# A graph network kernel: scan inputs left in PSUM, and a first stage with all steps of a group in one turn

## What was changed

Four things. The mask of the backward scans (`ended`) is written in place into the PSUM bank that it came from, and the scan reads it there; the matmul that refills the bank waits for the scan (`spread_out`) where it waited for the mask. In the conv stage ScalarE's sigmoid factor and the product go to PSUM, and the scan reads the product there. In the first stage the lags are smaller, the two matmuls of a tile (204 and 8 columns) are one of 212 columns, the row search has two pairs of banks in turn, and the subtraction of the two ends is another VectorE operation with the same result. In the setup the row indices are computed ahead of the search table.

```diff
-        w_edge0 = mem(top, "w_edge0", [P, 2 * H])
-        w_chain = mem(top, "w_chain", [D, L - 1, ROW])
+        w_first = mem(top, "w_first", [P, FIRST_W])          # FIRST_W = 3 * 68 + 8
+        w_chain = w_first[0:D, 0:CHAIN_W].rearrange("p (l w) -> p l w", w=ROW)
+        w_edge0 = w_first[:, CHAIN_W:FIRST_W]
...
-            ROWS_CONVERTED, KEEP_READY, INDICES_READY, WEIGHTS_SUMMED = 1, 2, 18, 46
+            ROWS_CONVERTED, KEEP_READY, INDICES_READY, WEIGHTS_SUMMED = 1, 2, 8, 46
...
+            pair_of = lambda k: 6 if k % 2 else 2
...
-                pipelined(sp, ((0, load_gates), (2, save_mid), (1, save_x), (4, save), (0, load)), slots=SLOTS)
+                pipelined(sp, ((0, load_gates), (0, load), (1, save_x), (1, save_mid), (2, save)), slots=SLOTS)
...
-                    v.tensor_tensor(edge[:, bass.ds(k * TPG, TPG), 0:D], norm[:, h, :, 0], norm[:, h, :, 1], ALU.subtract).then_inc(subtracted, 1)
+                    v.scalar_tensor_tensor(out=edge[:, bass.ds(k * TPG, TPG), 0:D], in0=norm[:, h, :, 0], scalar=1.0, in1=norm[:, h, :, 1],
+                                           op0=ALU.mult, op1=ALU.subtract).then_inc(subtracted, 1)
...
-                pipelined(v, ((3, normalize), (2, variance), (2, look_up), (1, center), (1, mark_reached), (1, gate_tables)), slots=SLOTS)
+                pipelined(v, ((1, center), (0, mark_reached), (1, variance), (1, normalize), (1, look_up), (1, gate_tables)), slots=SLOTS)
...
-                pipelined(s_, ((2, scales), (3, take), (4, edge_out), (1, squares)), slots=SLOTS)
+                pipelined(s_, ((1, squares), (1, scales), (2, edge_out), (1, take)), slots=SLOTS)
...
                     for t in range(TPG):
-                        mine = norm_t[:, t * P:(t + 1) * P]
-                        width = (L - 1) * ROW
-                        t_.matmul(bank[4 + t // 2][:, (t % 2) * width:(t % 2 + 1) * width], mine[0:D], w_chain[:].rearrange("p l w -> p (l w)"),
-                                  start=True, stop=True)
-                        last = t_.matmul(bank[5][:, 2 * width + t * 2 * H:2 * width + (t + 1) * 2 * H], mine, w_edge0[:], start=True, stop=True)
+                        last = t_.matmul(bank[4 + t // 2][:, (t % 2) * FIRST_W:(t % 2 + 1) * FIRST_W], norm_t[:, t * P:(t + 1) * P], w_first[:],
+                                         start=True, stop=True)
...
-                    t_.wait_ge(looked_up, at(k, back=1))
+                    t_.wait_ge(looked_up, at(k, back=2))
                     for t in range(TPG):
-                        to = bank[6 + t // 2][:, (t % 2) * (P + 2):(t % 2 + 1) * (P + 2)]
+                        to = bank[pair_of(k) + t // 2][:, (t % 2) * (P + 2):(t % 2 + 1) * (P + 2)]
...
-                pipelined(t_, ((3, transposes), (4, edges), (1, search), (1, gate_ends)), slots=SLOTS)
+                pipelined(t_, ((1, transposes), (0, search), (1, edges), (1, gate_ends)), slots=SLOTS)
...
                     def weights(k, g, s, turn):
-                        t_.wait_ge(ended_ready, at(k, back=2))
+                        t_.wait_ge(spread_out, at(k, back=2))
...
-                        v.scalar_tensor_tensor(out=ended[:, s % 2], in0=keep[:, s % 2], scalar=0.0, in1=bank[s % 2][0:D],
+                        v.scalar_tensor_tensor(out=bank[s % 2][0:D], in0=keep[:, s % 2], scalar=0.0, in1=bank[s % 2][0:D],
                                                op0=ALU.is_equal, op1=ALU.mult).then_inc(ended_ready, 1)
...
-                        v.tensor_tensor_scan(out=h_new[:, s % 2, ::-1], data0=keep[:, s % 2, ::-1], data1=ended[:, s % 2, ::-1],
+                        v.tensor_tensor_scan(out=h_new[:, s % 2, ::-1], data0=keep[:, s % 2, ::-1], data1=bank[s % 2][0:D, ::-1],
                                              initial=h_new[:, 1 - s % 2, 0:1], op0=ALU.mult, op1=ALU.add).then_inc(spread_out, 1)
... (the last gather stage likewise)
-                    s_.activation(gate[D:P, s % 2], soft[0:D, s], ACT.Exp, scale=-1.0).then_inc(gate_ready, 1)
+                    s_.activation(bank[4 + s % 2][D:P], soft[0:D, s], ACT.Exp, scale=-1.0).then_inc(gate_ready, 1)
...
-                    v.tensor_tensor(gate[0:D, s % 2], gate[D:P, s % 2], soft[D:P, s], ALU.mult).then_inc(message_ready, 1)
+                    v.tensor_tensor(bank[4 + s % 2][0:D], bank[4 + s % 2][D:P], soft[D:P, s], ALU.mult).then_inc(message_ready, 1)
...
-                    v.tensor_tensor_scan(out=wide[0:D, bass.ds(g * GE + 1, GE)], data0=keep[:, s], data1=gate[0:D, s % 2],
+                    v.tensor_tensor_scan(out=wide[0:D, bass.ds(g * GE + 1, GE)], data0=keep[:, s], data1=bank[4 + s % 2][0:D],
                                          initial=wide[0:D, bass.ds(g * GE, 1)], op0=ALU.mult, op1=ALU.add).then_inc(summed, 1)
```

More of the change, by code:

```diff
@@ L34 @@
 EDGE_W = D + 2 * H
+CHAIN_W = (L - 1) * ROW
+FIRST_W = CHAIN_W + 2 * H
 HALF = 98
@@ L318, in _ @@
                 link(v.tensor_copy(ahead_f[:], ahead_i[:]))
+                v.wait_ge(pe_step, 1)
+                link(v.tensor_copy(src_f[:], bank[0][:, 0:TILES]))
+                link(v.tensor_copy(dst_f[:], bank[1][:, 0:TILES]))
+                link(v.tensor_copy(src_row[:], src_f[:]))
+                link(v.tensor_scalar(tmp_f[:], dst_f[:], float(N - 1), None, ALU.min))
+                link(v.tensor_copy(dst_row[:], tmp_f[:]))
+                assert count[0] == INDICES_READY
+                link(v.tensor_tensor(last_f[:], dst_f[:], bank[2][:, 0:TILES], ALU.not_equal))
                 link(v.memset(steps_f[:], 1.0))
@@ L328, in _ @@
                 link(v.tensor_copy(limit[:], rows_f[0:HALF, 1, :, P - 1]))
[L329 to L336, removed]
                 link(v.tensor_scalar(tmp_f[:], dst_f[:], float(-FAR), None, ALU.add))
@@ L352, in _ @@
                 link(v.memset(w_row[:], 0.0))
-                link(v.memset(w_edge0[:], 0.0))
+                link(v.memset(w_first[:], 0.0))
                 eye = ident[0:D, 0:D].unsqueeze(1).broadcast_to([D, L, D])
@@ L395, in _ @@
                 t.wait_ge(ident_ready, 1)
-                t.wait_ge(dve_step, 3)
+                t.wait_ge(dve_step, ROWS_CONVERTED)
                 for n, src_rows in enumerate((0, 1, 3)):
@@ L546, in look_up @@
                     tiles = bass.ds(k * TPG, TPG)
-                    found = banks[:, 6:8, 0:2 * (P + 2)].rearrange("p b (t q) -> p b t q", q=P + 2)
+                    found = banks[:, pair_of(k):pair_of(k) + 2, 0:2 * (P + 2)].rearrange("p b (t q) -> p b t q", q=P + 2)
                     mine = src_f[:, tiles].rearrange("p (b t) -> p b t", b=2).unsqueeze(3).broadcast_to([P, 2, 2, P + 1])
@@ L584, in gate_tables @@
                         for n in range(2):
-                            link(v.tensor_copy(carry_in[:, n], bank[n + 1][0:1, 0:Q]))
+                            link(v.tensor_copy(carry_in[:, n], bank[1][0:1, n * Q:(n + 1) * Q]))
                         v.tensor_scalar(carry_in[:, 2:4], carry_in[:, 0:2], -1.0, BIG, ALU.add, ALU.mult)
-                pipelined(v, ((3, normalize), (2, variance), (2, look_up), (1, center), (1, mark_reached), (1, gate_tables)), slots=SLOTS)
+                pipelined(v, ((1, center), (0, mark_reached), (1, variance), (1, normalize), (1, look_up), (1, gate_tables)), slots=SLOTS)
             @block.scalar
@@ L616, in edge_out @@
                     s_.wait_ge(chain_saved, k * (16 * (L - 1)) + 16)
+                    made = banks[:, 4:6, 0:2 * FIRST_W].rearrange("p b (t w) -> p b t w", t=2)
                     for n in range(2):
                         last = s_.activation(chain_rows[:, :, 2 * n:2 * n + 2].rearrange("p l t w -> p t l w"),
-                                             bank[4 + n][:, 0:2 * (L - 1) * ROW].rearrange("p (t l w) -> p t l w", t=2, w=ROW), ACT.Copy)
+                                             made[:, n, :, 0:CHAIN_W].rearrange("p t (l w) -> p t l w", w=ROW), ACT.Copy)
                     last.then_inc(rows_ready, 1)
-                    both = bank[5][:, 2 * (L - 1) * ROW:2 * (L - 1) * ROW + TPG * 2 * H].rearrange("p (t e) -> p t e", e=2 * H)
-                    s_.activation(edge[:, tiles, D:ROW], both[:, :, 0:H], ACT.Copy)
-                    s_.activation(self_logit[:, tiles], both[:, :, H:], ACT.Copy).then_inc(logits_ready, 1)
-                pipelined(s_, ((2, scales), (3, take), (4, edge_out), (1, squares)), slots=SLOTS)
+                    s_.activation(edge[:, tiles, D:ROW].rearrange("p (b t) h -> p b t h", b=2), made[:, :, :, CHAIN_W:CHAIN_W + H], ACT.Copy)
+                    s_.activation(self_logit[:, tiles].rearrange("p (b t) h -> p b t h", b=2), made[:, :, :, CHAIN_W + H:], ACT.Copy).then_inc(logits_ready, 1)
+                pipelined(s_, ((1, squares), (1, scales), (2, edge_out), (1, take)), slots=SLOTS)
             @block.tensor
@@ L664, in gate_ends @@
                         for n in range(2):
```

(11 more changed lines are left out.)

## The program it belongs to

```python
# x [50000, 64], src and dst [25000] (dst sorted), edge_attr [25000, 64]
def gat_layer(h, src_e, dst_e, W, al, ar, b):      # 4 heads, 4 layers
    fs = (h @ W).reshape(N, H, D)
    e = leaky_relu(einsum(fs, al)[src_e] + einsum(fs, ar)[dst_e], 0.2)
    alpha = softmax of e over the edges of each dst (self loops included)
    return segment_sum(alpha * fs[src_e], dst_e, N).sum over heads + b
x = x + gat(relu(layernorm(x)))
h = relu(layernorm(x))
total = batch_norm(concat(h[src], h[dst], edge_attr) @ W_full + b_full)
filter, core = split(total)
update = segment_sum(sigmoid(filter) * softplus(core), dst, N)
out = x + softplus(h + batch_norm(update))
```

## Baseline

| what | us |
|---|---|
| time, median of 3 runs (3091.41 to 3760.55) | 3116.09 |
| the profiled execution: time / span | 3100.39 / 3098.5 |
| PE busy / DVE busy | 2303.9 / 2165.0 |
| ACT busy / POOL busy | 1258.2 / 1434.6 |
| PE granted clock, mean of the span | 0.835 |
| first stage, mean of one gather (L198, src / dst rows) | 1.010 / 0.986 |
| spread stages, mean of one gather (L1030) | 1.021 |
| last gather stage, mean of one gather (L1262) | 1.049 |
| conv stage, mean of one scatter (L1516) | 1.116 |
| backward scan in the spread (L1116) / forward scan (L912), mean | 1.271 / 1.273 |

### Profiler output for the unedited kernel

One profiled execution on the slowest core, in us unless ns is written; L12 is line 12 of the kernel. 1 busy time (PEld: TensorE's weight loads), 2 busy tenths in 40 slices (PEclk: granted clock), 3 DMA queues, 4 the chain that ended last, 5 costly groups with the idle time before them and its releaser, 6 DMA issues. The chain is left out here.

```text
span 3098.5 us, 38691 instructions
## 1 busy us (share of the span) xinstructions
PE 2303.9 (74%) x11090; PEld 1533.5 (49%) x11090; DVE 2165.0 (70%) x3732; ACT 1258.2 (41%) x2648; POOL 1434.6 (46%) x1405
## 2 busy tenths in 40 slices
PE   1998888599899389888749988839989982110675
PEld 1766566355576245466425556425546551000565
DVE  4766666577776577677467778557879877665698
ACT  0333323244332134333124433214436657664687
POOL 5777777100577400277700067730037774777000
PEclk9999999999865589877569977659989996555898
DMA  2444343011354101255201145302223331222464
GB/s 65 118 122 108 109 111 109 23 46 48 98 129 96 20 31 47 59 134 129 43 13 48 45 111 136 78 17 65 77 77 88 78 74 40 66 70 68 162 200 139
DMA packets 336334, 255.28 MB, mean 82 GB/s; under 512 B 175728, under 2 KB 284591, under 8 KB 336106
## 3 DMA queue, kind: packets, MB, share of 16 engines
q1 hardware_dynamic: 292222, 204.02, 22.2%
q0 software_dynamic: 43904, 48.80, 7.7%
HBM read 132.22 MB, written 124.48 MB: 83 GB/s over the span
## 5 line engine op out<-in xcount | busy, mean ns | idle before, releaser
L1030 POOL DMA_INDIRECT edge<-table,row_of_source x588 | 600.4, 1021 | 830.8 <-POOLq L819 652.5
L912 DVE TENSOR_TENSOR_SCAN wide<-keep,wide,banks 64x512 f32<-64x512 uint8 x196 | 249.5, 1273 | 187.7 <-issue 161.2
L968 PE MATMUL banks<-scaled_t,w_heads 128*64 128x512 f32 x784 | 380.1, 607 | 0.0
L1262 POOL DMA_INDIRECT edge<-table,row_of_x x196 | 205.7, 1049 | 299.0 <-POOLq L819 238.3
L946 ACT ACTIVATE ring<-wide 128x512 f32<-128x512 f32 x196 | 123.6, 631 | 424.5 <-DVE wide L912 424.5
L1170 ACT ACTIVATE wide<-h_new 64x512 f32<-64x512 f32 x147 | 92.6, 630 | 471.1 <-DVE h_new L1116 471.1
L1078 PEld LDWEIGHTS banks<-w_edge_full,wide 128*128 128x128 f32 x1176 | 216.7, 275 | 130.0 <-issue 113.2
L1078 PE MATMUL banks<-w_edge_full,wide 128*128 128x72 f32 x1176 | 224.6, 357 | 64.7 <-DVE self_logit L1126 63.3
L975 PEld LDWEIGHTS banks<-w_row,ring 128*128 128x128 f32 x1568 | 189.9, 191 | 161.0 <-issue 149.3
L1516 POOL DMA_INDIRECT node_rows<-rows_conv,scatter_row x196 | 218.7, 1116 | 91.2 <-issue 58.5
L1071 PE MATMUL banks<-wide,w_row 128*64 128x512 f32 x294 | 237.3, 904 | 19.3 <-DVEq L1103 10.1
(11 more groups left out here) (303 smaller groups left out, 4669.6 us busy)
## 6 DMA issues: line engine op xcount, KB each, us to landing
node_rows<-x_out SPq DMA_DIRECT2D x97, 256.0 KB, 3.0
wide<-node_rows SPq DMA_DIRECT2D x48, 512.0 KB, 3.7
table<-chain_rows SPq DMA_DIRECT2D x147, 136.0 KB
table<-rows SPq DMA_DIRECT2D x147, 136.0 KB, 2.2
nodes<-in_x_dram SPq DMA_DIRECT2D x97, 128.0 KB
table<-x_out SPq DMA_DIRECT2D x97, 128.0 KB, 2.5
out_dram<-n_soft SPq DMA_DIRECT2D x48, 256.0 KB, 2.1
sources<-src_pad SPq DMA_DIRECT2D x49, 196.0 KB
```

The lines of the kernel that those rows point to most:

```text
L912: v.tensor_tensor_scan(out=wide[0:D, bass.ds(g * GE + 1, GE)], data0=keep[:, s], data1=bank[2 + s][0:D], initial=wide[0:D, bass.ds(g * GE, ...
L968: last = t_.matmul(bank[2 + s][0:D], w_heads[:, l, pair], scaled_t[:, s, pair], start=pair == 0, stop=pair == 1)
L1030: pool.indirect_dma_start(out=edge[:, at_tile], out_offset=None, in_=tables[l], in_offset=bass.IndirectOffsetOnAxis(ap=row_of_source[:, at ...
L1262: pool.indirect_dma_start(out=edge[:, tile, 0:D], out_offset=None, in_=tables[l], in_offset=bass.IndirectOffsetOnAxis(ap=row_of_x1[:, tile ...
```

## Timing with the edit

Change in run time: -3.2%.

The changed kernel takes 3008.9 us (median of 4, 3005.5 to 3012.5). Beside runs of the kernel before on the same chips the ratio is 0.968 [0.962, 0.975]; a run of the kernel before that took 3760.6 us, in a slower state, is left out of it. The profiled execution took 3011.4 us with a span of 3009.5 us, where the one of before had 3098.5 us: 89 us less.

A forecast was written before the change was run, and what follows sets the result against it. GpSimd, issuing row gathers and scatters back to back, was taken as the bound. Terms of 56 + 15 + 1 = 72 us from 3116 gave 3044 us, stated as 3035 us given a run at 3091; range 2975 to 3090.

The forecast's parts named there:

- conv term: Conv stage: product and scan with one operand in PSUM get back 18 of the scatters' 27 us excess.
- strongest rival: Backward scan holds GpSimd up for its state or byte mask, not its second operand; about 3100 us; within 2% 0.31.
- this step: Gathers: excess over 0.95 us read as VectorE holding GpSimd up when both operands come from SBUF.
- spread term: Spread stages: 28 of the gathers' 45 us excess come back, since TensorE sets the pace of part of the groups.
- last gather term: Last gather stage: 10 of the gathers' 20 us excess come back, since VectorE is nearly full.
- First stage: First stage: stays bound by GpSimd, nothing per group; drain shortens from 32.6 to about 17 us, 15 us back.
- forecast's rival: First stage: the in-turn wait for the mid store stretches it; part of the about 3100 us case, within 2% 0.31.
- Setup: Setup: earlier row indices give about 1 us, since VectorE's weights end that block at the same time.
- later release of the mask's bank: Mask's PSUM bank: its later release costs nothing, as the scan two groups back is long done.

## Afterwards

### Why the prediction was right

The forecast was a gain of 72 us: 28 in the spread stages, 10 in the last gather stage, 18 in the conv stage, 15 in the first stage and 1 in the setup. It was taken from a time of 3116 us and then lowered by 9 us, as another run of before lay at 3091 us, to 3035 us. The kernel took 3009 us, and between the profiled executions lie 89 us. By stage they are 43.2, 16.4, 8.6, 19.3 and 2.3 us (and 0.7 us the other way): the mechanism held, and every term was off. The conv term was 9 us too large and the others together 27 us too small; that these offset each other in part was luck.

**Main cause: the scans no longer hold GpSimd up.** In the spread, last gather and conv stages GpSimd issues indirect DMAs back to back and sets the length of the stage. A VectorE instruction with both input streams in SBUF holds up an indirect DMA that begins while it runs. The backward scan did so to the spread gathers, 43.0 us in 146 meetings; with one stream in PSUM 144 meetings cost 0.5 us, and the spread stages became 43.2 us shorter. With the PSUM part of the change alone the kernel's span fell by 69.0 us of the 89 (ratio of the times 0.980). And in one kernel with mixed places the gathers took 1.031 us where the scan read SBUF though the mask was written to PSUM, and 0.953 us where the scan read PSUM though the mask was written to SBUF. So it is what the scan reads. The forecast's strongest rival was that the scan does it by its running state or its byte mask: it has both in either kernel, so that is out. The Trainium skill, "SBUF — State Buffer", section "Who interferes with whom", has a VectorE instruction with two SBUF inputs contend with a GpSimd instruction that reads SBUF, and one with at most one such input, outside the two-port modes, not. By that rule the traces agree for the backward scan, the product and the mask. For the conv scan they leave it open: with its product in PSUM, 17 of 46 scatters that met it still carry 4.3 us.

**The evidence for this step was thinner than it looked.** The forecast compared a gather inside the scan with one beside a subtraction that reads an operand from PSUM. But that subtraction began 0.12 us behind the gather, and so soon behind one even an instruction with both inputs in SBUF cost nothing: in the spread stages of before the node rows' centering, which has them there, began up to 0.27 us behind 69 gathers, and none of these took over 0.96 us. The row that tests it stood in the same trace: the mask ahead of the backward scan, which reads its bytes from SBUF and the sums from PSUM (timeline of before, first spread stage):

```profile
869.63 0.67 DVE L1109 SCALAR_TENSOR_TENSOR ended<-keep_next,banks 64x512 f32<-64x512 uint8 x1
869.86 0.94 POOL L1030 DMA_INDIRECT edge<-table,row_of_source  x1 [0.30 <-issue]
```

78 gathers of these stages began inside that mask, and none took over 0.95 us.

**Size of the spread term, too small.** The forecast gave 28 of 45 us, since TensorE sets the pace of some groups (6.2 us against GpSimd's 5.1). The whole 43 us came. In the changed kernel's first spread stage some scans do follow each other in 6.25 us, but others in 4.36 us, and GpSimd, which may run four groups ahead, began a group every 4.99 to 5.32 us all through; over the three stages it waited for a scan 8 times of 588, 0.3 us each, no longer than its usual issue. So the slower groups did not stop it. The length of the second spread stage is 196 gathers at their mean plus issue, and 9 us more: 196 x (1.031 + 0.30) = 261 us of 269.9 before, 196 x (0.947 + 0.30) = 244 us of 253.5 after.

**Size of the last gather term, too small.** It was taken as 10 of 20 us, with VectorE nearly full; 16.4 us came. VectorE had room: it was busy 189 of 230 us in the middle of that stage before, and 192 of 220 us after. From the first gather to the end of the last one 266.4 us became 247.8 us, and 2.2 us went to a longer tail behind it. Part of the gain is luck: of the 20 us, 15.3 stood in gathers that began inside the scan, and 5.1 in gathers inside the centering and the normalization, which have both inputs in SBUF and were not touched. They met fewer gathers after, and carry 1.0 us.

**Size of the conv term, too large.** 18 of 27 us were forecast, without a reason for the share, and 8.6 came. The product and the scan, which the change touches, did carry 25.6 us before. What the forecast left out is that GpSimd and VectorE shift against each other when one gets faster. The mask behind the scan, inside which no scatter had begun before, then held 36 of them for 12.1 us, and 4.3 us stayed with the scan. With the scan's sums in PSUM as well, 40 scatters met the mask without a delay, and the stage fell from 291.2 to 282.7 us: 17.1 us below the 299.8 us of before, close to the 18 of the forecast.

**First stage: right in kind, a little small.** The forecast was no gain per group, as GpSimd's eight gathers take all of it, and 15 us from a shorter drain (the time from the last group's first reduction to the next stage's first instruction). A gather every 1.31 us became one every 1.30 us, and the drain fell from 32.6 to 13.7 us, 18.9 us. The step that was thin is where it comes from: with the matmuls left in two the new lags still give 16.0 us, and with the lags left as they were the merged matmul still gives 12.1 us (old lags: four turns, and three of them hold a product that takes 6 us in two matmuls a tile and about 2 us in one). Both figures include whatever the second pair of banks gives. The store that the normalization waits for in the same turn, by which the forecast's rival had the stage grow, costs 0.9 us in 36 of the 49 groups on VectorE (its idle time before that instruction), hidden behind GpSimd.

**Setup: 2.3 us where 1 was forecast.** The first gather was issued at 15.5 us and not at 17.9, and the block ended 2.3 us earlier. Its end lay 3.0 to 3.1 us behind the end of its last gather in both kernels, and 3.6 and then 0.6 us behind VectorE's last copy of the weights: it went with GpSimd's gathers and not with the weights, which the forecast had end at the same time.

**The later release of the mask's bank** was forecast to cost nothing, and held: with the matmul waiting for the scan but the scan reading SBUF again, two spread stages took 270.5 and 269.9 us, and in the kernel before 269.9 and 269.8 us.

**What was not tried:** why 9.6 us of the scatters' excess stay with the mask out of the way, what the second pair of banks is worth by itself, and whether the other form of the subtraction matters.

### What to carry to other kernels

Where GpSimd issues indirect DMAs back to back, look at the spread of their durations: one that is 0.95 us alone and 1.4 us when it begins inside a VectorE instruction names its culprit, and the sum of such delays is the price. Move one input of that VectorE instruction to PSUM (its duration did not change here: 1.27 us), and then look again at every other instruction with two SBUF inputs in the stage, since the meetings move. The first stage here still has such a price: in the changed kernel, gathers that began inside a VectorE instruction carry 12.8 us there, 8.8 of them beside instructions with two tensors in SBUF and 4.0 beside the comparisons of the row search (L545 and L546), which read one tensor and a column of limits from SBUF. Where one engine sets the pace of a stage, a shorter chain pays once, in the drain: here 18.9 us of 509, and nothing per group.

### What the runs showed of the hardware beyond that

TensorE's granted clock fell to 0.68 of its full 2.4 GHz on average in the first stage, between its two levels, once the stage asked for less of it (238 of 455 us busy), and with the product in two matmuls again (407 of 455 us busy) it was 1.00. For the pace a low granted clock there was a sign of an idle engine and not a loss: both stages ran at 1.30 to 1.31 us a gather. In the drain, where TensorE is waited for, it did cost something. The last group's product took 3.19 us in the changed kernel, at a granted clock of 0.50, and 1.67 us with the old lags, at 1.00 (timelines, changed kernel and then old lags):

```profile
541.38 3.19 PE L648 MATMUL banks<-w_first,norm_t 128*128 128x212 f32 x8 [0.69 <-ACT norm_t L615]
```

```profile
549.75 1.67 PE L648 MATMUL banks<-w_first,norm_t 128*128 128x212 f32 x8 [2.55 <-ACT self_logit L628]
```

The delay of a gather is a wait for the end of the VectorE instruction and not a slowdown, as three places in the timeline of the kernel before show:

```profile
909.42 0.94 POOL L1030 DMA_INDIRECT edge<-table,row_of_source  x1 [0.30 <-issue]
909.60 1.27 DVE L1116 TENSOR_TENSOR_SCAN h_new<-keep_next,h_new,ended 64x512 f32<-64x512 uint8 x1
...
985.16 1.28 DVE L1116 TENSOR_TENSOR_SCAN h_new<-keep_next,h_new,ended 64x512 f32<-64x512 uint8 x1
985.66 1.53 POOL L1030 DMA_INDIRECT edge<-table,row_of_source  x1 [0.30 <-issue]
...
992.78 1.28 DVE L1116 TENSOR_TENSOR_SCAN h_new<-keep_next,h_new,ended 64x512 f32<-64x512 uint8 x1
993.81 1.01 POOL L1030 DMA_INDIRECT edge<-table,row_of_source  x1 [0.30 <-issue]
```

A gather that began 0.50 us after the scan's start took 1.53 us, and ended 0.75 us after the scan's end; one that began 0.25 us before the scan's end took 1.01 us, and ended 0.76 us after it. Undisturbed it is 0.94 us. One that began 0.18 us ahead of a scan took 0.94 us, and none of some 40 gathers of the spread stages that began at most 0.2 us ahead of one was delayed: the scan holds a gather only if it already runs when the gather begins.
